# L1 mixture: gate and up products with the weights stationary, so that the hidden tile comes out turned

## The diff under test

For each of the gate and the up product, a loop over four blocks m of 128 hidden columns is laid around the six passes. In each, the 128x128 block of the weights' part is stationary and the tile's 128 rows move. The result has hidden columns on the partitions and tokens along the row, four blocks side by side in the same PSUM bank. The transposes of the hidden tile and their semaphore go, and ScalarE and VectorE make the turned parts from `hidden` in SBUF instead of from PSUM.

```diff
-                    for k, (x, w, c) in enumerate(passes):
-                        if k == 4 and which == 0:
...
-                        last = pe.matmul(psum[:, bank, :], x[:, c, :], w[:, slot, which, c, :],
-                                         start=k == 0, stop=k == len(passes) - 1)
+                    for m in range(MT):
+                        for k, (x, w, c) in enumerate(passes):
+                            if m == 0 and k == 4 and which == 0:
...
+                            last = pe.matmul(psum[:, bank, m * P:(m + 1) * P], w[:, slot, which, c, m * P:(m + 1) * P], x[:, c, :],
+                                             start=k == 0, stop=k == len(passes) - 1)
...
-                def turn_hidden(n):
-                    pe.wait_ge(hidden_ready, n + 1)
-                    if n >= 1:
-                        pe.wait_ge(hT_lo_ready, n)
-                    for m in range(MT):
-                        last = pe.transpose(psum[:, 5, m * P:(m + 1) * P], hidden[:, n % 2, m * P:(m + 1) * P], core.ident[:, :])
-                    last.then_inc(h_turned, 1)
...
-                    turn_hidden(n)
...
-                    act.wait_ge(h_turned, n + 1)
+                    act.wait_ge(hidden_ready, n + 1)
...
-                    act.activation(hT_hi[:, n % 2, :, :], psum[:, 5, :].rearrange("p (m n) -> p m n", m=MT),
+                    act.activation(hT_hi[:, n % 2, :, :], hidden[:, n % 2, :].rearrange("p (m n) -> p m n", m=MT),
...
-                    dve.tensor_tensor(hT_lo[:, n % 2, :, :], psum[:, 5, :].rearrange("p (m n) -> p m n", m=MT),
+                    dve.tensor_tensor(hT_lo[:, n % 2, :, :], hidden[:, n % 2, :].rearrange("p (m n) -> p m n", m=MT),
...
-                    if n >= 2:
-                        dve.wait_ge(h_turned, n - 1)
```

More of the change, by code:

```diff
@@ L2268, in l1_mixture @@
         silu_ready, hidden_ready = sem("silu_ready"), sem("hidden_ready")
-        h_turned, hT_hi_ready, hT_lo_ready = sem("h_turned"), sem("hT_hi"), sem("hT_lo")
+        hT_hi_ready, hT_lo_ready = sem("hT_hi"), sem("hT_lo")
         x_turned, xT_hi_ready, xT_lo_ready = sem("x_turned"), sem("xT_hi"), sem("xT_lo")
@@ L2348, in product @@
                     passes = [(x, w, c) for x, w in ((hi, w_hi), (hi, w_lo), (lo, w_hi)) for c in range(DC)]
-                    for k, (x, w, c) in enumerate(passes):
-                        if k == 4 and which == 0:
[L2351 to L2354, removed]
-                        last = pe.matmul(psum[:, bank, :], x[:, c, :], w[:, slot, which, c, :],
-                                         start=k == 0, stop=k == len(passes) - 1)
+                    for m in range(MT):
+                        for k, (x, w, c) in enumerate(passes):
+                            if m == 0 and k == 4 and which == 0:
+                                if n < SHARED:
+                                    pe.wait_ge(x_lo_ready, DC)
+                                else:
+                                    pe.wait_ge(xT_lo_ready, n - SHARED + 1)
+                            last = pe.matmul(psum[:, bank, m * P:(m + 1) * P], w[:, slot, which, c, m * P:(m + 1) * P], x[:, c, :],
+                                             start=k == 0, stop=k == len(passes) - 1)
                     return last
```

## The program it belongs to

```python
def _L1_ffn_ref(x, gate_w, beta, gate_proj_w, up_proj_w, down_proj_w, shared_gate_w, shared_up_w, shared_down_w):
    E, H, M, K = 8, 256, 512, 2
    xt = x.reshape(-1, H)
    logits = xt @ gate_w.T
    _, idx = jax.lax.top_k(logits + beta, K)
    probs = jax.nn.sigmoid(jnp.take_along_axis(logits, idx, axis=-1))
    c = jnp.zeros((B, E), xt.dtype).at[jnp.arange(B)[:, None], idx].add(probs)
    g = jnp.einsum('bh,ehm->bem', xt, gate_proj_w)
    u = jnp.einsum('bh,ehm->bem', xt, up_proj_w)
    h = jax.nn.silu(g) * u
    eo = jnp.einsum('bem,emh->beh', h, down_proj_w)
    combined = jnp.einsum('beh,be->bh', eo, c)
    ...
    return (combined + shared_out).reshape(B0, S0, H0)
```

## Baseline

| what | value |
|---|---|
| median of 3 runs | 1842.52 us |
| the profiled execution's own time | 1843.56 us |
| its span | 1841.8 us |
| PE busy | 1651.2 us (90%) |
| DVE busy | 882.2 us (48%) |
| ACT busy | 1178.2 us (64%) |
| 1713 to 1740 us (shared tiles): PE busy, granted clock, DMA share | 23.41 of 27 us, 0.72, 0.69 |
| 1740 to 1760 us (routed tiles): the same | 19.71 of 20 us, 1.00, 0.87 |
| 1760 to 1780 us (routed tiles): the same | 19.75 of 20 us, 1.00, 0.95 |
| 1780 to 1800 us (routed tiles): the same | 17.91 of 20 us, 1.00, 0.92 |

### Its profile

The page is one execution under the profiler, slowest core; times in us unless marked ns, Lnnn a source line. Parts: engine busy times, 40 slices in busy tenths (PEclk is TensorE's granted clock), DMA queues, the critical chain, the costliest instruction groups (busy, mean ns, idle before and its releaser), DMA issues. The chain is left out here.

```text
span 1841.8 us, 33539 instructions
## 1 busy us (share of the span) xinstructions
PE 1651.2 (90%) x13583; PEld 1150.4 (62%) x13583; DVE 882.2 (48%) x1371; ACT 1178.2 (64%) x1480; POOL 721.6 (39%) x368
## 2 busy tenths in 40 slices
PE   5889999999999999999999776969999999867895
PEld 2566777777667777777766445757445744444674
DVE  3465465565655656556551444556002500264585
ACT  1147777777777777777773323337998799624483
POOL 2007667686556867677684031021000100110344
PEclk9899999999999999999999888879999999977798
DMA  5470000000301200000030200025653555400594
GB/s 182 132 246 7 2 18 7 18 7 7 99 12 70 92 7 18 7 13 7 1 91 1 69 1 1 20 87 132 134 98 67 124 86 96 128 1 2 197 304 157
DMA packets 95128, 126.45 MB, mean 69 GB/s; under 512 B 22968, under 2 KB 74016, under 8 KB 90880
## 3 DMA queue, kind: packets, MB, share of 16 engines
q1 hardware_dynamic: 91712, 120.66, 24.3%
q0 software_dynamic: 768, 2.10, 0.3%
q10 hardware_dynamic: 2496, 1.54, 0.3%
HBM read 76.79 MB, written 26.48 MB: 56 GB/s over the span
## 5 line engine op out<-in xcount | busy, mean ns | idle before, releaser
L836 POOL TENSOR_TENSOR sums<-sums,probs 128x1024 f32<-128x1024 f32 x223 | 531.0, 2381 | 236.0 <-ACT probs L872 219.5
L949 DVE TENSOR_REDUCE part_max<-psum_banks 128x2 f32<-128x1024 f32 (+1 forms) x256 | 312.5, 1224 | 282.1 <-PE psum_banks L1100 254.9
L890 ACT ACTIVATE psum_banks<-shift 128x1024 f32<-128x1024 f32 x256 | 258.9, 1037 | 16.9 <-DVE shift L970 11.3
L2953 ACT ACTIVATE probs<-psum_banks,k_inv_norm 128x1024 f32<-128x1024 f32 x256 | 258.0, 1254 | 1.9 <-PE psum_banks L2968 1.9
L872 ACT ACTIVATE probs<-psum_banks 128x1024 f32<-128x1024 f32 x240 | 233.6, 1023 | 36.4 <-PE psum_banks L1188 36.0
L1218 PE MATMUL psum_banks<-probs,values 128*64 128x256 f32 x2048 | 251.1, 387 | 0.0
L1188 PE MATMUL psum_banks<-q_hi,keys 64*128 64x256 f32 x2048 | 214.8, 285 | 0.7 <-ACT psum_banks L890 0.7
L1188 PEld LDWEIGHTS psum_banks<-q_hi,keys 64*128 64x128 f32 x2048 | 181.5, 188 | 17.4 <-issue 11.7
L1218 PEld LDWEIGHTS psum_banks<-probs,values 128*64 128x64 f32 x2048 | 136.1, 137 | 84.5 <-issue 27.1
L2980 PE MATMUL psum_banks<-probs,values 128*32 128x256 f32 x2048 | 165.8, 396 | 3.0 <-ACT probs L2953 3.0
L855 ACT ACTIVATE values<-psum_banks 128x512 f32<-128x512 f32 x128 | 76.8, 600 | 117.0 <-PE psum_banks L1144 117.0
(11 more groups left out here) (494 smaller groups left out, 2767.9 us busy)
## 6 DMA issues: line engine op xcount, KB each, us to landing
k_pairs<-keys SPq DMA_DIRECT2D x192, 128.0 KB, 4.1
c_parts<-ctx_parts SPq DMA_DIRECT2D x48, 256.0 KB, 3.8
w_gate_up<-in_L_ffn_gate_proj_w SPq DMA_DIRECT2D x15, 512.0 KB, 4.6
w_gate_up<-in_L_ffn_up_proj_w SPq DMA_DIRECT2D x15, 512.0 KB, 5.7
w_down<-in_L_ffn_down_proj_w SPq DMA_DIRECT2D x15, 512.0 KB, 7.4
wk_pair<-wkv_parts SPq DMA_DIRECT2D x16, 256.0 KB, 2.9
wv_quad<-wkv_parts SPq DMA_DIRECT2D x8, 512.0 KB, 3.9
ctx_parts<-cA_hi SPq DMA_DIRECT2D x2, 2048.0 KB, 12.4
```

Of the source, the lines that this page charges most:

```text
L836: pool.tensor_tensor(sums[:, :, :, :], probs[:, 0, :, :, :] if step == 1 else sums[:, :, :, :], probs[:, step % SLOTS, :, :, :], ALU.add). ...
L890: act.activation(psum[:, bank:bank + 2, :].rearrange("p h (k q) -> p h k q", q=L), shift[:, m % 2, :, None, :].to_broadcast([P, 2, 2, L]), ...
L949: dve.tensor_reduce(part_max[:, :, i, c], psum[:, bank:bank + 2, 0:width], AX, ALU.max).then_inc(m_read, 1)
L2953: act.activation(probs[:, step % PROB_SLOTS, :, :], psum[:, bank:bank + 2, :].rearrange("p t (a q) -> p (t a) q", q=L), ACT.Exp, scale=inv ...
```

## Forecast, written ahead of the run

TensorE and VectorE's work between tiles were taken to pace the routed loop; 24 us for fourteen steps, about 2 less half a microsecond for the last tile and about 8 for shared tiles make 33.5 on 1842.5: 1876 us, range 1862 to 1889.

## Timing with the edit

Change in run time: +2.3%.

With the change the kernel takes 1886.36 us (median of four runs, 1882.54 to 1890.49), without it 1842.55 us (1841.19 to 1844.38, four runs): a ratio of 1.0231 with a 95% interval of 1.0201 to 1.0260. The change costs 43.8 us. The profiled execution of the changed kernel took 1883.81 us, its span is 1882.1 us.

The account below looks back on a forecast made before the run.

Parts of the forecast that it names:

- the short matmul: Gate and up products: each 128-column matmul takes 0.107 us, so the 48 of a tile make 5.1 us.
- the piece between two tiles: Routed loop: about 2.1 us pass from the up product's end to the next gate product, with or without transposes.
- the shared tiles: Four shared tiles: about 8 us more, partly at a granted clock of 0.72, partly hidden in an existing wait.
- The other way: Short matmuls cost by columns, 0.06 us each; loop stays transfer-bound, time near 1841 us; faster 0.03, within 0.2% 0.03.
- The removed transposes win almost nothing in the loop: Routed loop: removing 0.44 us of transposes wins nothing, as the next gate product also waits for VectorE.
- The routed tiles: Routed part: a tile takes 7.2 us against a mean of 5.5 us; fourteen steps of 1.7 us more are 24 us.
- weight transfers would no longer hold the loop up: Routed loop: at 7.2 us a tile, weight transfers, which twice held the tiles up before, no longer do.
- The end of the loop: Last tile: its products add about 2 us, less half a microsecond of transposes and their wait.

## Afterwards

### Why the prediction was right

The forecast was 1876 us, in a range of 1862 to 1889 us, slower with a chance of 0.94; measured were 1886.36 us, 43.8 us more than the 1842.55 us before. The direction, the mechanism and the range held. The range held narrowly: the median is 2.6 us under its upper end, and one of four executions, 1890.49 us, lay above it. Of the sum, 33.5 us against 43.8 us, three sizes were low: the short matmul, the piece between two tiles, and the shared tiles.

**Main cause.** Each routed tile's gate and up products were twelve matmuls of 512 columns and became 48 matmuls that load 128x128 weights each and move only 128 rows. One of them costs 0.112 us, that is 5.4 us a tile instead of 3.0 us. Of the 43.8 us, the fourteen routed steps hold 30.7 us, the shared tiles 11.5 us and the end of the loop 1.6 us. It is the load that costs. With half of the weight columns loaded (64 instead of 128) the same 48 matmuls went down to 0.060 us each and the kernel took 1851.2 us. With half of the rows moved instead, one still cost 0.112 us at full clock (that kernel took 1946.6 us, with a granted clock of 0.50 to 0.67 in the routed tiles). The Trainium skill, "TensorE: Matmul & The Clock Gate", section "LDWEIGHTS (loading the stationary operand)", puts the nanoseconds of a load at its columns divided by 1.2, which makes, as estimates, 107 ns for 128 columns and 53 ns for 64. At full clock the trace agrees to within 7 ns, with 112 and 60 ns; at a granted clock of 0.50 it was 213 ns for 128 columns, and there the measurement decides. By the same page of the Trainium skill, section "Back-to-back issue gap", the sustained distance of 128-column matmuls is about 81 ns; here it was 112 ns, and the measurement decides.

**The other way** would have been that short matmuls cost by their columns, 0.06 us each, and that the time ends near 1841 us. It did not come: the 128 moved rows cost 0.112 us, and so did 64.

**The price of a short matmul** was read from fours of 128-column products elsewhere in the kernel, between 0.095 and 0.12 us, and set at 0.107 us. It was 0.112 us: 48 times 0.005 us, or 0.24 us a tile, too low.

**The removed transposes win almost nothing in the loop.** This was forecast because VectorE's product for the hidden tile and its split of the next gate weights lie between two tiles and take about 2.1 us with or without them. The changed kernel's trace bears it out: the split ended at 1762.85 us, the next gate product started at 1762.95 us, and 2.2 us lie between the up product's last matmul and that start. No run kept the transposes beside the short matmuls, so for the changed kernel this is read from the trace alone. In the kernel before without the transposes, its parts of the hidden tile still made from PSUM, a routed step became 0.13 us shorter, not 0.44 us; the whole kernel took 1837.9 us, 4.4 us less.

**The routed tiles** were forecast to go from 5.5 to 7.2 us a step, 24 us for fourteen steps. They went from 5.39 to 7.58 us, 30.7 us. The 5.39 us came out as 5.5 us because 1816.7 us, taken as the start of the last gate product, lies in the up product that follows it (the gate product starts at 1815.16 us). The 7.58 us are 5.38 us of short matmuls and 2.20 us from there to the next tile; the two terms had been 5.1 and 2.1 us. That weight transfers would no longer hold the loop up was right: all steps are equal.

**The shared tiles** were forecast at 8 us more, "partly at a granted clock of 0.72". They took 11.5 us more. The step that failed is that the clock of the kernel before was taken over. There it rose about 15 us after the first gate product; with short matmuls it stayed at 0.50 for 24 us, from 1709 to 1733 us. At that level a short matmul costs 0.213 us. The 9 us more at half the clock are about 4.5 us, by estimate, more than the 3.5 us that the forecast lacked. With the old form of product in these four tiles alone, the kernel took 1872.8 us, the stage 24.9 us instead of 38.2 us, and the clock rose after 11 to 12 us.

**The end of the loop** was forecast at about 1.5 us more (2 us of the last tile's products less half a microsecond), and came to 1.6 us.

**What was not seen.** The parts of the hidden tile are now made from SBUF instead of PSUM, and VectorE's subtraction for the low part takes 2.87 us instead of 0.68 us wherever it starts while GpSimd subtracts the down weights. Otherwise it takes 0.69 us from SBUF too, as in four of the changed kernel's nineteen tiles and in all tiles of the kernel with half of the rows moved. In the changed kernel this costs nothing that shows: with PSUM as its source again it took 1887.4 us. In the kernel before, without transposes, it costs about 14 us (1852.8 us, 9.1 us more than the kernel before, against 1837.9 us, 4.4 us less). It is a second limit of 6.33 us a step under the one of 7.58 us: with half of the weight columns loaded the step fell to 6.33 us and not to the 5.1 us that the cheaper matmuls would have allowed by estimate, so about half of their gain was lost. VectorE's subtraction ended 0.54 to 0.57 us after GpSimd's in every tile of the changed kernel in which it had started behind it, as if it had waited for it. The Trainium skill, "SBUF — State Buffer", section "SBUF: two separate sides", says that a VectorE instruction with two SBUF inputs and a GpSimd instruction that reads SBUF take a shared pair of ports in turn, each for a whole instruction; the trace agrees, VectorE's end at 1767.10 us being 0.55 us after GpSimd's at 1766.55 us.

### What to carry to other kernels

Before turning a product round so that its result needs no transposes, count the weight loads and not only the multiplications. Here 48 matmuls of 0.112 us, paced by their loads, stood against 12 of about 0.23 us and 4 transposes of 0.11 us, and what the transposes gave back in a step was mostly hidden behind VectorE's work. When a source moves from PSUM to SBUF, look whether GpSimd reads SBUF at the same time; a VectorE subtraction grew fourfold, and behind a slower engine nothing in the kernel's time showed it.

### What the hardware showed that was not expected

- TensorE's granted clock fell in a stretch in which TensorE was never idle. With 128x128 loads and 64 rows moved, it was 0.50 over 39 us and 0.66 to 0.67 around them, all at 100% busy; with 128 rows moved it was 1.00. So moving less made the kernel 60 us slower (1946.6 against 1886.4 us). The distance between matmuls goes from 0.112 to 0.213 us at the lower level (1.2 GHz), with 64 rows moved as with 128.
- A busy row in the profile is no sign of a risen clock: the changed kernel's TensorE was busy for 23.19 of 24 us at 0.50.
- Two subtractions met that both read SBUF, one of 128x512 on VectorE and one of 128x1024 on GpSimd. VectorE's went from 0.68 to 2.87 us, GpSimd's from 2.41 to 2.48 us in the changed kernel, and to 2.85 us in the kernel before without transposes.
